# Extra products at the start, gate tail in PSUM, and input norms of sequences 6 and 7 on GpSimd

### What is the reference?

```python
x = L0_attn_x                                  # (8, 512, 128) float32
xn = _layernorm(x, axis=-1)
# s: 8 layers of linear attention (phi = elu + 1, 16 heads of 8) and a GELU MLP
# (128 -> 512 -> 128), each with a residual and a LayerNorm; then a last LayerNorm
s = _L0_attn_ref(xn, ...)
# g: LayerNorm, batch norm of the sequence mean, softmax over 8 experts, the best expert per
# sequence: relu(z @ W_down[idx]) @ W_up[idx], scaled by its probability; then SiLU
g = _silu(_L0_ffn_ref(xn, ...))
x = x + s * g
return x
```

### What does the change do?

Three edits come together. `pe_keep_busy` issues fp32 products of two constants into `att_ps`, which nothing reads, at seven places ahead of and in the first two periods. The input norms of sequences 6 and 7 go from ScalarE (in periods 4 and 5) to GpSimd (behind its periods 2 and 3). In the tail, the two shift computations go from VectorE to GpSimd, the gates of sequences 4 and 5 stay in their PSUM banks instead of `gate_tm`, VectorE gates sequences 4 to 7 and GpSimd 0 to 3 (before: 5 to 7, and 0 to 4), the reciprocal deviations of sequences 6 and 7 are taken in two calls, and the stores have another order.

```diff
--- before.py
+++ after.py
@@ -152,13 +152,12 @@
             g_ps_s g_sb_s kv_ps_s blk_s kvo_ps_s kvo_sb q_ks_s den_s den_e_s rden_s qn qn_ps qn_fm
             t2a t2m t1a t1m att_done h1_s st1_s mv1_s h2_s st2_s mv2_s st3_s mv3_s lnv_s rstd_s mr_s shift_s
             z1n t1_ps z1hi_s z1lo_s up gelu down z2n
-            fin_in fin_rows y_a y_s zf_n last_c y_d fin_c fin_tail gate_tail fin_mul fin_ready out_sent
+            fin_in fin_rows y_a y_s zf_n last_c y_d fin_c fin_tail gate_tail fin_mul fin_ready fin_gated out_sent
             tl_st_s tl_mv_s tl_ln_s tl_r_s tl_mr_s tl_sh_s ew_scaled""".split()
         s = {n: sem(n) for n in names}
         y_ready, expert_in = ([sem(f"{n}{w}") for w in range(SEQS)] for n in ("y_ready", "expert_in"))
-        FIN_POOL, GATE_POOL = 6, 5
-        fin_gated = [sem("fin_gated_pool"), sem("fin_gated_dve")]
+        FIN_POOL, GATE_POOL = 6, 4
         LOADS_A, LOADS_B = 8 * 16, 8 * 16
@@ -232,8 +231,14 @@
+        def pe_keep_busy(pe, products):
+            for _ in range(products):
+                nc.tensor.matmul(att_ps[:, 0, :], ident[:, :], centre[:, :], start=True, stop=True)
         def pe_fold_att_first(pe):
             pe.wait_ge(s["const_ready"], CONSTS_EARLY)
+            pe_keep_busy(pe, 8)
             pe.wait_ge(s["raw_a0"], 3 * 16)
             nc.tensor.matmul(up_ps[1][:, 0:3 * D], centre[:, :], raw_att[:, :, :].rearrange("p a d -> p (a d)"),
                              start=True, stop=False)
@@ -405,6 +410,14 @@
                 i = b * TT + t
                 nc.scalar.activation(z_tm[:, b, t, :], x_tm[:, b, t, :], ACT.Identity, scale=r_x[:, i:i + 1],
                                      bias=shift_x[:, i:i + 1]).then_inc(s["xz"], 1)
+        def pool_xz(pool, b):
+            pool.wait_ge(s["xz"], b * TT)
+            pool.wait_ge(s["shift_x_s"], group_of[b] + 1)
+            for t in range(TT):
+                i = b * TT + t
+                nc.gpsimd.tensor_scalar(z_tm[:, b, t, :], x_tm[:, b, t, :], r_x[:, i:i + 1], shift_x[:, i:i + 1],
+                                        ALU.mult, ALU.add).then_inc(s["xz"], 1)
@@ -632,7 +645,8 @@
             act.wait_ge(s["e_up"], i + 1)
             if i == TANH:
                 act.wait_ge(s["gate_bc_ready"], 2)
-            nc.scalar.activation(gate_tm[:, w, :, :], e_up_bank[i], ACT.Silu,
+            out = gate_tm[:, w, :, :] if w < GATE_POOL or w in tail_ps else e_up_bank[i]
+            nc.scalar.activation(out, e_up_bank[i], ACT.Silu,
                                  scale=gate_bc[:, w:w + 1]).then_inc(s["gated"], 1)
@@ -809,7 +823,7 @@
                 return s["gate_bc_ready"], 2
             return None
-        def pe_period(pe, l, b, between=None):
+        def pe_period(pe, l, b, between=None, behind_kvo=0, behind_queries=0, behind_state=0):
             p, att, ln1, ffn, ln2, proj, state = stages(l, b)
             keys = p + 1 if att else UNITS
             if ffn:
@@ -841,6 +855,8 @@
                 if b == 0:
                     pe.wait_ge(s["wo_ready"], l + 1)
                 pe_kvo(pe, p)
+            if behind_kvo:
+                pe_keep_busy(pe, behind_kvo)
             if ffn:
                 pe_down(pe, p - 2, (2,))
             if p == UNITS - 1:
@@ -851,12 +867,16 @@
                 pe_z1_transpose(pe, p - 1, p + 2 if state else UNITS)
             if att:
                 pe_qn_transpose(pe, p)
+            if behind_queries:
+                pe_keep_busy(pe, behind_queries)
             if ffn:
                 pe_down(pe, p - 2, (3,))
             if state:
                 if ln1:
                     pe.wait_ge(s["z1lo_s"], p)
                 pe_state_transpose(pe, p + 2, (b + 2) % SEQS)
+            if behind_state:
+                pe_keep_busy(pe, behind_state)
             if att:
                 pe_att(pe, p)
@@ -1202,7 +1222,7 @@
         FIRST_LAST = UNITS - SEQS
-        tail_ps = {6: small_ps, 7: down_ps}
+        tail_ps = {6: small_ps[:, :, :], 7: down_ps[:, :, :]}
         def dve_h2_tail(dve, u):
             dve.wait_ge(s["down"], u + 1)
@@ -1255,11 +1275,13 @@
             for t in range(TT):
                 nc.vector.bn_aggr(tl_mv[:, slot * TT + t, :], tl_st[:, slot * TT + t, :]).then_inc(s["tl_mv_s"], 1)
-        def dve_tail_shift(dve, first, last, calls):
+        def pool_tail_shift(pool, first, last, calls):
             c = slice(first * TT, last * TT + TT)
-            nc.vector.tensor_tensor(tl_m[:, c], tl_mv[:, c, 0], tl_r[:, c], ALU.mult).then_inc(s["tl_mr_s"], 1)
-            dve.wait_ge(s["tl_mr_s"], calls)
-            nc.vector.tensor_tensor(tl_sh[:, c], ones[:, c], tl_m[:, c], ALU.subtract).then_inc(s["tl_sh_s"], 1)
+            pool.wait_ge(s["tl_r_s"], calls)
+            pool.sem_inc(s["pool_waited"], 1)
+            nc.gpsimd.tensor_tensor(tl_m[:, c], tl_mv[:, c, 0], tl_r[:, c], ALU.mult).then_inc(s["tl_mr_s"], 1)
+            pool.wait_ge(s["tl_mr_s"], calls)
+            nc.gpsimd.tensor_tensor(tl_sh[:, c], ones[:, c], tl_m[:, c], ALU.subtract).then_inc(s["tl_sh_s"], 1)
         def dve_final_norm(dve, w):
             dve.wait_ge(s["shift_s"], UNITS - 1)
@@ -1269,9 +1291,6 @@
                                         ALU.mult, ALU.add).then_inc(s["zf_n"], 1)
-        def gated_by(w):
-            return (0, w) if w < GATE_POOL else (1, w - GATE_POOL)
         def pool_final_affine(pool, w, gain=True, bias=True):
             if gain:
@@ -1288,24 +1307,25 @@
             else:
                 engine.wait_ge(s["gated"], w - TANH + 1)
-        def final_gate(ns, engine, w):
-            i, n = gated_by(w)
-            gate_ready(engine, w)
-            engine.wait_ge(s["fin_ready"], w + 1)
-            ns.tensor_tensor(gate_tm[:, w], gate_tm[:, w], z_tm[:, w], ALU.mult).then_inc(fin_gated[i], 1)
-        def final_residual(ns, engine, w):
-            i, n = gated_by(w)
-            engine.wait_ge(fin_gated[i], n + 1)
-            ns.tensor_tensor(gate_tm[:, w], gate_tm[:, w], x_tm[:, w], ALU.add).then_inc(y_ready[w], 1)
+        def pool_final_gate(pool, w):
+            gate_ready(pool, w)
+            pool.wait_ge(s["fin_ready"], w + 1)
+            nc.gpsimd.tensor_tensor(gate_tm[:, w], gate_tm[:, w], z_tm[:, w], ALU.mult).then_inc(s["fin_gated"], 1)
+            pool.wait_ge(s["fin_gated"], w + 1)
+            nc.gpsimd.tensor_tensor(gate_tm[:, w], gate_tm[:, w], x_tm[:, w], ALU.add).then_inc(y_ready[w], 1)
         def dve_gate_tail(dve, w):
-            bank = tail_ps[w]
             gate_ready(dve, w)
-            dve.wait_ge(s["fin_tail"], TT * (w - 5))
-            nc.vector.tensor_tensor(bank[:, :, :], gate_tm[:, w], bank[:, :, :], ALU.mult).then_inc(s["gate_tail"], 1)
-            dve.wait_ge(s["gate_tail"], w - 5)
-            nc.vector.tensor_tensor(gate_tm[:, w], bank[:, :, :], x_tm[:, w], ALU.add).then_inc(y_ready[w], 1)
+            if w in tail_ps:
+                bank, factor = tail_ps[w], gate_tm[:, w]
+                dve.wait_ge(s["fin_tail"], TT * (w - 5))
+            else:
+                bank, factor = e_up_bank[w], z_tm[:, w]
+                dve.wait_ge(s["fin_ready"], w + 1)
+            nc.vector.tensor_tensor(bank, factor, bank, ALU.mult).then_inc(s["gate_tail"], 1)
+            dve.wait_ge(s["gate_tail"], w - GATE_POOL + 1)
+            nc.vector.tensor_tensor(gate_tm[:, w], bank, x_tm[:, w], ALU.add).then_inc(y_ready[w], 1)
         def dve_period(dve, l, b, early=None, between=None, gap=None):
             p, att, ln1, ffn, ln2, proj, state = stages(l, b)
@@ -1421,7 +1441,7 @@
                     sp.dma_start(ew_up[0:HID, b, :], W_up[bass.ds(e, 1)].rearrange("a h d -> h (a d)")).then_inc(expert_in[b], 16)
                     sp.dma_start(ew_up[HID:HID + 1, b, :], b_up[bass.ds(e, 1)]).then_inc(expert_in[b], 16)
-                for w in (0, 1, 2, 3, 5, 6, 4, 7):
+                for w in (0, 1, 2, 4, 5, 3, 6, 7):
                     sp.wait_ge(y_ready[w], 1)
                     sp.dma_start(out_dram[:, w], gate_tm[:, w]).then_inc(s["out_sent"], 16)
                 sp.wait_ge(s["out_sent"], 16 * SEQS)
@@ -1471,6 +1491,8 @@
                 pool.wait_ge(c, CONSTS)
                 for b in range(2, SEQS):
                     pool_period(pool, 0, b)
+                    if b in (2, 3):
+                        pool_xz(pool, b + 4)
                 for l in range(1, L - 1):
                     for b in range(SEQS):
                         pool_period(pool, l, b)
@@ -1483,24 +1505,30 @@
                 pool_period(pool, L, 1)
                 pool_final_affine(pool, 2)
                 pool_last_affine(pool, 5)
+                pool_tail_shift(pool, S_F3, S_F4, 1)
                 for w in range(2):
-                    final_gate(nc.gpsimd, pool, w)
-                    final_residual(nc.gpsimd, pool, w)
+                    pool_final_gate(pool, w)
+                pool_tail_shift(pool, S_F5, S_F5, 2)
                 for w in range(3, FIN_POOL):
                     pool_final_affine(pool, w)
```

(33 more changed lines are left out.)

### What did one profiled run look like?

The page is one execution under the profiler, slowest core; times in us unless marked ns, Lnnn a source line. Parts: engine busy times, 40 slices in busy tenths (PEclk is TensorE's granted clock), DMA queues, the critical chain, the costliest instruction groups (busy, mean ns, idle before and its releaser), DMA issues.

```text
span 838.0 us, 19239 instructions
## 1 busy us (share of the span) xinstructions
PE 802.9 (96%) x5914; PEld 732.5 (87%) x5914; DVE 760.1 (91%) x2665; ACT 739.9 (88%) x1320; POOL 411.9 (49%) x396
## 2 busy tenths in 40 slices
PE   5899999999999999999999999999999999999993
PEld 3698899999999999999999999999999999988863
DVE  6999989989899899999899898998999899999987
ACT  4788999989998899988999899988999899988875
POOL 3444445444544454445444454544454454556778
PEclk9899999999999999999999999999999999999996
DMA  5110101000010100101010100101000000000002
GB/s 152 42 51 2 46 1 35 3 23 23 2 36 2 45 2 3 33 2 45 1 36 2 45 1 2 36 2 45 1 23 15 1 2 2 1 19 9 2 4 98
DMA packets 26264, 18.76 MB, mean 22 GB/s; under 512 B 4354, under 2 KB 22195, under 8 KB 26164
## 3 DMA queue, kind: packets, MB, share of 16 engines
q1 hardware_dynamic: 25300, 16.95, 7.1%
q10 hardware_dynamic: 864, 0.59, 0.2%
HBM read 15.43 MB, written 2.10 MB: 21 GB/s over the span
## 4 chain that ended last, share of the span: by engine, by line
PE 79%; DVE 9%; ACT 6%; issue 3%; POOL 1%; DMA 1%; SPq 1%; POOLq 0%; DVEq 0%; ACTq 0%
PE down_ps L764 21%; PE att_ps L725 6%; PE small_ps L695 6%; PE up_ps L754 5%; PE up_ps L756 5%; PE up_ps L755 5%; PE t_ps L673 4%; PE t_ps L732 4%; PE kq_ps L685 3%; PE kq_ps L686 3%; PE kq_ps L687 3%; DVE z_lo L1052 3%; ACT z_hi L919 2%; PE up_ps L716 2%; PE small_ps L703 2%
## 5 line engine op out<-in xcount | busy, mean ns | idle before, releaser
L764 PE MATMUL down_ps<-w_use,hid 128*128 128x128 f32 x2048 | 259.4, 275 | 0.7 <-ACT hid L870 0.7
L764 PEld LDWEIGHTS down_ps<-w_use,hid 128*128 128x128 f32 x2048 | 244.0, 192 | 2.2 <-ACT hid L870 1.8
L1070 POOL TENSOR_TENSOR res_ffn<-z_tm,g_ffn 128x512 f32<-128x512 f32 x64 | 81.8, 1278 | 235.5 <-DVE k_e L1183 230.8
L1059 POOL TENSOR_TENSOR res_att<-z_tm,g_att 128x512 f32<-128x512 f32 x64 | 82.4, 1288 | 153.3 <-DVE h L1010 142.5
L870 ACT ACTIVATE hid<-up_ps 128x512 f32<-128x512 f32 x192 | 113.8, 594 | 19.1 <-PE up_ps L756 11.7
L1022 DVE BATCH_NORM_STATS2 st<-h 128x6 f32<-128x128 f32 x504 | 107.4, 276 | 0.1
L925 ACT ACTIVATE z_tm<-h,shift,rstd 128x128 f32<-128x128 f32 x248 | 102.2, 486 | 1.5 <-DVE shift L1039 1.5
L1073 POOL TENSOR_TENSOR res_ffn<-res_ffn,ffn_row 128x512 f32<-128x512 f32 x64 | 84.0, 1313 | 5.0
L754 PE MATMUL up_ps<-z_hi,w_hi 128*128 128x512 f32 x192 | 86.1, 448 | 0.2
L1062 POOL TENSOR_TENSOR res_att<-res_att,att_row 128x512 f32<-128x512 f32 x64 | 82.3, 1286 | 5.0
L685 PE MATMUL kq_ps<-w_kq_hi,zq_hi 128*128 128x256 f32 x256 | 82.0, 320 | 1.5 <-DVE zq_lo L963 1.5
(11 more groups left out here) (224 smaller groups left out, 1960.4 us busy)
## 6 DMA issues: line engine op xcount, KB each, us to landing
raw_w<-in_L_attn_W SPq DMA_DIRECT2D x15, 256.0 KB, 4.4
out_y<-gate_tm SPq DMA_DIRECT2D x8, 256.0 KB, 2.1
bias_bc<-in_L_attn_c SPq DMA_DIRECT2D x7, 256.0 KB, 4.2
x_tm<-in_L_attn_x SPq DMA_DIRECT2D x3, 512.0 KB, 7.6
raw_rows<-in_L_attn_be SPq DMA_DIRECT2D x15, 64.0 KB, 4.0
raw_g<-in_L_attn_g SPq DMA_DIRECT2D x14, 64.0 KB, 3.2
x_tm<-in_L_attn_x SPq DMA_DIRECT2D x2, 256.0 KB, 3.5
raw_rows<-in_L_attn_bo SPq DMA_DIRECT2D x8, 64.0 KB, 3.5
```

The source lines that it names most:

```text
L764: last = nc.tensor.matmul(down_ps[:, t, :], hid[:, j, t * P:(t + 1) * P], w2_use[:, j, :], start=(j == 0), stop=(j == FC - 1))
```

### What were the times without the change?

| quantity | value |
|---|---|
| time, median of 3 runs (lowest to highest) | 839.96 us (839.2 to 841.47) |
| the profiled execution's own time | 839.73 us |
| its span | 838.0 us |
| busy: TensorE / VectorE / ScalarE / GpSimd | 802.9 / 760.1 / 739.9 / 411.9 us |
| chain of waits: TensorE / VectorE / ScalarE | 79% / 9% / 6% |
| granted TensorE clock, mean | 0.985 |

### What happened to the run time?

Change in run time: -0.16%.

| quantity | before | after |
|---|---|---|
| time, median of 12 runs (lowest to highest) | 840.14 us (839.2 to 842.03) | 838.98 us (837.74 to 840.23) |
| ratio to before, 95% interval | | 0.9984 (0.9976 to 0.9992) |
| the profiled execution's own time | 839.73 us | 837.74 us |
| its span | 838.0 us | 836.0 us |

What follows compares the result with a forecast made beforehand. TensorE was taken to set the pace mid-kernel, unchanged; start 1.8, periods 4 and 5 1.4 and tail 1.8 us sum to 5.0 us. With some not met, the likeliest time is 835.4 us, 8 in 10 between 833.6 and 837.8 us.

Steps and rivals of the forecast that it cites:

- The side: Whole kernel: whether the change makes it faster or slower; chances faster 0.87, within 0.3% 0.10, slower 0.03.
- the band of 0.3%: Whole kernel: the outcome of a time within 0.3% of the kernel before, chance 0.10.
- the tail: End of kernel: GpSimd does one sequence less, VectorE loses shift work; both end near 833 us, 1.8 us saved.
- the start: 20.8 to 26 and 34 to 41 us: added products keep TensorE at full clock, saving 0.8 and about 1.0 us.
- GpSimd's stall: GpSimd, from about 39 us: waits for sequence 6's shift at about 52.95 us, then catches up; charged 0.1 us.
- its own sum: Whole kernel: savings of 1.8 + 1.4 + 1.8 = 5.0 us, of which some was expected not to be met.
- The step that failed: GpSimd after its wait for sequence 6's shift: catches up just in time for the next unit's first norm; 0.1 us.
- Relief of ScalarE in periods 4 and 5: Without ScalarE's 1.65 us input norm ahead of VectorE's awaited copy: 1.2 us in period 4, 0.3 us in period 5.
- the stretch ahead of it: Start, key and query products of unit 1: VectorE behind them has only 0.58 us idle, so 0.8 us counted.
- The way to the other side: GpSimd's stall makes VectorE's first norms of periods 3 and 4 late by 2 to 3 us each; about 843 us.

### Why was the prediction wrong?

The forecast was 835.4 us (833.6 to 837.8); the kernel took 838.98 us, against 840.14 us before. The side was right, though the 0.16% is inside the band of 0.3% that had been given a chance of 0.10, and the time lies 3.6 us above the likeliest one. The measured gain is what is left of three parts: the tail gives 1.9 us and the start 0.4 us, and the moved norms take 1.8 us back. Without the tail the side would have been the wrong one.

**The main cause: moving the input norms of sequences 6 and 7 to GpSimd was forecast to give 1.4 us (1.5 us of relief for ScalarE, less 0.1 us for GpSimd's stall), and it costs 1.8 us.** Done alone in the kernel before, it gives 842.01 us against 840.19 us; undone in the changed kernel, it gives 837.44 us instead of 838.98 us. The two profiles say the same: periods 3 to 5 of the first layer, cut at VectorE's `z_lo`, take 40.97 us after and 39.13 us before. This error is 3.2 us, and that of the start, below, 1.4 us. Together they are more than the 3.6 us, because the forecast had left 0.4 us off its own sum and because the whole gained 0.8 us more than the parts taken singly.

**The step that failed** is "It then catches up just in time for the first norm of the next unit, and I charge 0.1 us". The stall was seen: GpSimd works through its list in order, and with the norm behind period 2 it idled 14.19 us for the shift of sequences 6 and 7. I asked only which semaphore would then come late, and none did. What I left out is when the delayed work runs. It ran from 51 to 66 us without a gap, under VectorE's small instructions from SBUF, and three of those stood until a GpSimd instruction was over: the denominators' addition of epsilon took 1.27 us instead of 0.18 us, the product of mean and deviation 0.82 us instead of 0.10 us, an affine matrix in period 4 1.40 us instead of 0.35 us. The first two lie on VectorE's chain to the first norm, for which ScalarE then waited 1.74 us; period 3 grew by 1.67 us. Two runs show that the lateness does it, and not the norms' own work: with the norms on ScalarE and only the wait left in GpSimd's list, period 3 was still 1.88 us longer, and with the norms one period later on GpSimd, the same instructions in another order, period 3 was back at 11.85 us and the kernel took 836.62 us. That the small instructions stand for an SBUF port that both engines need is read from their ends (0.03 to 0.08 us behind GpSimd's), from the reduction that kept its 0.66 us and from the reciprocal that kept its 0.55 us; no run varied the port itself. The Trainium skill states such a port, shared by the two and held for a whole instruction ("SBUF — State Buffer", "Who interferes with whom").

The trace of the kernel before had shown it twice. The product of mean and deviation in period 1 took 0.79 us under a GpSimd addition, against 0.15 us for the same shape in period 2. And the subtraction of 1.19 us in the tail, which I had named as VectorE's work to be saved, took that long only beside a GpSimd multiplication of 1.26 us: it ended 0.03 us behind it, and over half the columns it took 0.16 us. I used the length and did not ask for its reason.

**Relief of ScalarE in periods 4 and 5, forecast 1.5 us.** It is real and smaller. With the norms one period later and no collision, period 4 is 0.88 us shorter and period 5 0.09 us, where 1.2 and 0.3 us were forecast: 1.0 us in all. VectorE's wait of 1.48 us fell only to 0.48 us, since the transpose ahead of ScalarE's copy then ends last.

**The start, forecast 1.8 us.** The added products alone gave 0.4 us (ratio 0.9993, 0.9984 to 1.0002). The forecast had two parts, 0.8 us up to VectorE's k_e of unit 1 and 1.0 us between 34 and 41 us. The first is there only in executions in which the products last until nearly the first attention product: from VectorE's first k_e to its second it is 9.39 us before, 8.43 us after, and 9.65 us in the profile of the products alone. In that one TensorE got through the early products faster (the same five took 1.28 us, not 2.22 us), then idled 3.59 us, and the clock was at half again. The second part is not there against the profile of before: VectorE works without a gap from 36.42 to 48.69 us before, at a clock of 0.71 from 36 to 41 us, and from 34.43 to 46.73 us after, at 1.00. I had noted this for the stretch ahead of it and forgotten it here. In one profile without the products the clock was at 0.55 and VectorE did wait, 2.0 us in all; such an execution has more to gain than the 1.0 us, but it is one of the two profiles without the products, and the medians are 0.4 us apart. Nor are the 2.0 us that the two profiles show at the start the change's alone: VectorE's first k_e begins 0.87 us earlier, behind an input transfer that VectorE waited 1.19 us for in one profile and not in the other.

**The tail, forecast 1.8 us, measured 1.88 us** between the last residual sum and the end, and within 0.07 us the same in every profile with the new tail and with the old one. Both engines end within 0.03 us of each other, at 832.2 us. One sequence less on GpSimd, the shifts off VectorE (1.19 us there, 0.20 us on GpSimd) and the gates read from PSUM (0.69 us for each sum against 1.63 us for the one that read SBUF twice while GpSimd worked) show in the timelines as forecast; no run took them singly.

**The way to the other side** that I had named, GpSimd's stall, was the right place with the wrong mechanism: a first norm that waits for GpSimd was forecast, and none waited. Its size was put at 2 to 3 us in each of two periods and it was 1.67 and 0.26 us net; the sum held 0.1 us of it.

The parts add up to -0.4 - 1.9 + 1.8 = -0.5 us against a measured -1.3 us (-2.0 to -0.7 by the interval). The difference is within the products' own interval, -1.3 to +0.2 us.

### What carries over to other kernels?

An engine that works through a list in order must not be given an early wait for late data: everything behind it moves, and it is not enough that no reader comes late, since the moved work also runs at another time, beside other instructions. Before moving work between VectorE and GpSimd, lay the two timelines beside each other and ask what each GpSimd instruction will then lie under; one place later in the list was worth 2.4 us here, and it missed the first collision by only 0.03 us. An instruction that is longer in one place than in another of the same shape is a warning to read before the move. Work that only fills a gap should last until the gap ends in every execution; a fixed number of products, of which the same five took 1.28 us in one execution and 2.22 us in another, does so in some.

### What did the runs show of the hardware that was not expected?

- VectorE instructions of 0.10 to 0.35 us from SBUF took 0.70 to 1.40 us beside a 1.27 us GpSimd instruction and ended 0.03 to 0.08 us behind it. A reduction of 0.66 us and a reciprocal of 0.55 us beside such an instruction kept their lengths. In the other direction, GpSimd's four norm instructions took 2.33 us beside VectorE's first norms, and 1.74 and 1.79 us elsewhere.
- The two products of the weight fold, which began at 6.02 and 6.03 us in two profiles, took 1.49 and 1.64 us in one and 1.30 and 0.91 us in the other, and five added products behind them 2.22 and 1.28 us, at a granted clock of 1.00 in both. VectorE's copy of the folded weights began at 8.14 to 9.12 us between the profiled executions. The statistics of the third group of inputs began at 11.38 to 12.48 us.
- TensorE idle for 0.87 and 1.10 us ahead of the first attention product kept 2.4 GHz behind it; idle for 2.57 us and more, with the added products ahead of it, it was at 1.2 GHz from 19 to 22 us.
